# Quarter-array masks, an expert input spread over the attention program, and three bank pairs for the last sums

### Which function is being tuned?

```python
h = _layernorm(x) * (1 + ca) + sa
x = x + ga * _L0_attn_ref(h, ...)            # causal latent attention, 16 heads
h = _layernorm(x) * (1 + cb) + sb
x = x + gb * _L0_ffn_ref(h, ...)             # fp6-quantised linear layer
h = _layernorm(x) * (1 + ca) + sa            # modulation of the second layer from here
x = x + ga * _L1_attn_ref(h, ...)            # causal attention with rotary embedding, 16 heads
h = _layernorm(x) * (1 + cb) + sb
x = x + gb * _L1_ffn_ref(h, ...)
...
# _L1_ffn_ref
mu = jnp.mean(x, axis=0); var = jnp.mean(jnp.square(x - mu), axis=0)     # over all 4096 tokens
xn = (x - mu) * jax.lax.rsqrt(var + BN_EPS) * gamma + beta
q = (xn @ w_q.T).reshape(b, n, 2, h, kd).transpose(2, 0, 1, 3, 4)
sim = jnp.einsum('pbnhd,hkpd->pbnhk', q, keys)
s, i = jax.lax.top_k(sim, k)                 # two sides, then the best 8 of their sums
...
o = jax.nn.gelu(jnp.einsum('bnd,bnhkd->bnhk', inputs, key_in[idx])) * jax.nn.softmax(scores)
return jnp.einsum('bnhk,bnhkd->bnd', o, key_out[idx])
```

### What was edited?

1. The masks: where two 128x128 matmuls wrote one mask for each parity of the heads, each is now written in two pieces by queries (the first 64 with all 128 keys, the last 64 with the last 64 keys). Each piece is a matmul on one 64x64 quarter of the array, and the four pieces of a pair use the four quarters.
2. `expert_input` is taken out. Its statistics, roots and normalising for chunks 0 to 5 go into cycles 277 to 285 of the long program, the turning of all eight chunks into the cycles behind the last sums, and its end (chunks 6 and 7, the statistics over tokens) behind the last cycle. The last phase's output is turned, divided and multiplied in halves, the first of them from cycle 284 on. `h3_t` now lies in memory throughout, and two tables of the long program share its place.
3. The last eight rounds of routed sums use three pairs of banks and three buffers in turn, where there were two.

```diff
+FIRST_OUT = CYCLES - 4
+LAST_OUT = ((CYCLES - 3, CYCLES - 2, CYCLES), (CYCLES + OUT_CYCLE + 1, CYCLES + OUT_CYCLE + 2, CYCLES + OUT_CYCLE + 3))
+H_READY = CHUNKS * (B - 1)
+H_STATS, H_ROOT, H_NORM = CYCLES - 11, CYCLES - 6, CYCLES - 5
+H_TURN = {CYCLES + OUT_CYCLE + c: c for c in range(H_READY + 2)}
+H_LAST = CYCLES + 6
+H_EARLY = 3
...
-        base = PHASE * (B + b + 1) + OUT_AT if b + 1 < B else CYCLES + OUT_CYCLE + 1
+        base = PHASE * (B + b + 1) + OUT_AT
         for u in range(CHUNKS):
-            step = cycle - base - OUT_STEP * u
-            if 0 <= step <= O_ADD:
-                yield b, u, step
+            for step in (O_TURN, O_MUL, O_ADD):
+                if cycle == (base + OUT_STEP * u + step if b + 1 < B else LAST_OUT[u][step]):
+                    yield b, u, step
...
+    if cycle == FIRST_OUT:
+        yield "out_first", QUADS - 1
+    if cycle in H_TURN:
+        yield "h", H_TURN[cycle]
...
+        h_in = [xn, val, even, odd, rnd, rnd_odd, xn, val]
+        bn = (max_parts[:, :, :, :].rearrange("p b a m -> p (b a m)").bitcast(F32)
+              .rearrange("p (n s) -> p n s", s=6))
+        mv, work = scale[:, 0, 0:2], inv[:, 0, 0:3]
...
+                def h_root(first, last, count):
+                    at = slice(R * first, R * last)
+                    pool.wait_ge(h_var, count)
+                    nc.gpsimd.tensor_tensor(k.rstd[:, at], k.tmp[:, 0, at], k.half[:, at], ALU.pow).then_inc(h_rstd, 1)
+
                 for cycle in range(FIRST, LAST):
                     quad, c = cycle // NU, cycle % NU
+                    if cycle == H_ROOT:
+                        h_root(0, H_READY, 1)
...
+                    if cycle == H_LAST:
+                        for c in range(H_READY, NCH):
+                            h_root(c, c + 1, c - H_READY + 2)
+                pool.wait_ge(bn_var, 1)
+                nc.gpsimd.tensor_tensor(work[:, 1:2], work[:, 0:1], k.half[:, 0:1], ALU.pow).then_inc(bn_root, 1)
...
+                def divide_half(job, u):
+                    quad = QUADS - 1
+                    s, g = quad // NG, quad % NG
+                    view = ring(job, u).rearrange("p (n h c) -> p n h c", h=QH, c=32)
+                    over = recip[:, quad % 2, tiles(u), :]
+                    dve.wait_ge(ring_full, job + 1)
+                    nc.vector.reciprocal(over, view[:, :, :, DH]).then_inc(rcp, 1)
+                    dve.wait_ge(rcp, quad + u + 1)
+                    dst = Y[s % 2][:, tiles(u), g * QH * DH:(g + 1) * QH * DH]
+                    nc.vector.tensor_tensor(dst.rearrange("p n (h c) -> p n h c", c=DH), view[:, :, :, 0:DH],
...
+                def h_stats(first, last, count):
+                    at = slice(R * first, R * last)
+                    dve.wait_ge(y_added, last)
+                    link(tile_stats(nc, k, range(R * first, R * last)))
+                    tile_moments(nc, k, link, at, h_var)
+
+                def h_normalise(c, count):
+                    dve.wait_ge(h_rstd, count)
+                    normalise(nc, dve, k, h_in[c], R * c).then_inc(h_norm, 1)
+
+                def h_sums(c):
+                    dve.wait_ge(ring_act, read_count("h", c))
+                    return nc.vector.bn_stats(bn[:, c, :], h3_t[:, h_cols(c)])
+
+                def h_affine():
+                    affine = k.affine
+                    link(nc.vector.bn_aggr(mv[:, :], bn[:, :, :]))
+                    nc.vector.tensor_scalar(work[:, 0:1], mv[:, 1:2], EPS, None, ALU.add).then_inc(bn_var, 1)
+                    dve.wait_ge(bn_root, 1)
+                    link(nc.vector.tensor_tensor(affine[:, 0:1], work[:, 1:2], k.bn_w[:, 0:1], ALU.mult))
+                    link(nc.vector.tensor_tensor(work[:, 2:3], mv[:, 0:1], affine[:, 0:1], ALU.mult))
+                    nc.vector.tensor_tensor(affine[:, 1:2], k.bn_w[:, 1:2], work[:, 2:3], ALU.subtract)
...
+                    if cycle == H_STATS:
+                        h_stats(0, H_READY, 1)
+                    if cycle == H_NORM:
+                        dve.wait_ge(lo_ready, 2 * CHUNKS * PHASES)
+                    if H_NORM <= cycle < H_NORM + H_READY // 2:
+                        for c in range(2 * (cycle - H_NORM), 2 * (cycle - H_NORM) + 2):
+                            h_normalise(c, 1)
+                    if cycle == CYCLES + OUT_CYCLE:
+                        h_stats(H_READY, H_READY + 1, 2)
+                for c in range(H_EARLY):
+                    h_sums(c)
+                h_stats(H_READY + 1, NCH, 3)
+                for c in range(H_READY, NCH):
+                    h_normalise(c, c - H_READY + 2)
+                for c in range(H_EARLY, NCH):
+                    ins = h_sums(c)
+                link(ins)
+                h_affine()
...
+                def h_take(c):
+                    job = JOB["h", c]
+                    scale_c, bias_c = h_gates(c)
+                    act.wait_ge(ring_full, job + 1)
+                    nc.scalar.activation(h3_t[:, h_cols(c)], ring(job, 0), ACT.Identity, bias=bias_c,
+                                         scale=scale_c).then_inc(ring_act, 1)
...
+                HALF = P // 2
+
                 def mask(quad, i):
                     job = JOB["form", quad, i]
                     first = True
                     for pairs, t, k0, w, at in pieces(i):
                         for n in range(len(pairs) if k0 <= t * P < k0 + w else 0):
                             x = at + n * w + t * P - k0
-                            for parity in range(2):
-                                nc.tensor.matmul(ring(job, parity)[:, x:x + P], k.ident16[:, :], k.mask_a[:, :],
-                                                 start=first, stop=False, skip_group_check=True)
+                            for late in range(2):
+                                queries = slice(late * HALF, (late + 1) * HALF)
+                                for parity in range(2):
+                                    rows = slice(HALF, P) if late != parity else slice(0, HALF)
+                                    shift = rows.start - queries.start
+                                    keys = slice(late * HALF, P)
+                                    nc.tensor.matmul(ring(job, parity)[queries, x + keys.start:x + keys.stop],
+                                                     k.ident16[rows, rows],
+                                                     k.mask_a[rows, keys.start + shift:keys.stop + shift],
+                                                     start=first, stop=False, skip_group_check=True)
                             first = False
...
+                def turn_first():
+                    quad = QUADS - 1
+                    job = JOB["out_first", quad]
+                    pe.wait_ge(out_ready, 2 * quad + 1)
+                    free(job)
+                    for n in range(R):
+                        last = nc.tensor.transpose(ring(job, 0)[:, n * P:(n + 1) * P], out_sb[:, n * P:(n + 1) * P],
+                                                   k.ident[:, :])
+                    last.then_inc(ring_full, 1)
...
+                def turn_h(c):
+                    job = JOB["h", c]
+                    pe.wait_ge(h_norm, c + 1)
+                    free(job)
+                    for j in range(R):
+                        last = nc.tensor.transpose(ring(job, 0)[:, j * P:(j + 1) * P], h_in[c][:, j, :], k.ident[:, :])
                     last.then_inc(ring_full, 1)
...
-def expert_input(nc, k, h3_t, affine):
...
-                def pair(it, first, last):
-                    for u in range(2):
-                        if not last:
-
-                            dve.wait_ge(xt_ready, 2 * it + (u + 1))
-                            if u == 0:
-
-                                dve.wait_ge(rstd_ready, it + 2)
-                            normalise(nc, dve, k, xn[u], (2 * it + (u + 2)) * (CH // P)).then_inc(xn_ready, 1)
-                        dve.wait_ge(h_ready, 2 * it + (u + 1))
-                        dve.sem_inc(held, 1)
-                        at = nc.vector.bn_stats(bn[:, bass.ds(2 * it + u, 1), :].rearrange("p a s -> p (a s)"),
-                                                h3_t[:, bass.ds((2 * it + u) * CH, CH)])
...
-    LAST_Y = ((Y_BANK, 1), (SUM_BANKS[2], SUM_BANKS[3] - SUM_BANKS[2]))
+    LAST_SUMS = (SUM_BANKS[0], ACT_BANKS[0], Y_BANK)
+    LAST_Y = ((SUM_BANKS[2], SUM_BANKS[3] - SUM_BANKS[2]), (Y_BANK, 1))
...
-            first = ACT_BANKS[0] if r % 2 else SUM_BANKS[0]
+            first = LAST_SUMS[r % 3]
...
-                    if r >= 2:
-                        act.wait_ge(g_made, BANKS * LAST_W + r - 1)
-                    nc.scalar.activation(high_sums[r % 2][:, :, :], round_tables(r)[:, 0, :, :], ACT.Copy,
+                    if r >= 3:
+                        act.wait_ge(g_made, BANKS * LAST_W + r - 2)
+                    nc.scalar.activation(high_sums[r % 3][:, :, :], round_tables(r)[:, 0, :, :], ACT.Copy,
...
+                        elif r == 2:
```

(90 more changed lines are left out.)

2 lines of the change are left out of this document (1 added, 1 removed).

### What does the profiler show before the change?

The page is one execution under the profiler, slowest core; times in us unless marked ns, Lnnn a source line. Parts: engine busy times, 40 slices in busy tenths (PEclk is TensorE's granted clock), DMA queues, the critical chain, the costliest instruction groups (busy, mean ns, idle before and its releaser), DMA issues. The chain is left out here.

```text
span 1685.2 us, 44961 instructions
## 1 busy us (share of the span) xinstructions
PE 1340.6 (80%) x18054; PEld 655.5 (39%) x18054; DVE 1290.8 (77%) x4158; ACT 922.1 (55%) x1702; POOL 511.8 (30%) x955
## 2 busy tenths in 40 slices
PE   5568998888888888888889989999653766777667
PEld 3323333333333323333333333333222664555656
DVE  1277786886787778678777867775289999999996
ACT  2127677667766665766676767767542223332223
POOL 3314234444553554454343333223300000000000
PEclk9559999999999989999999999999976667787668
DMA  6432212201410221131022122110000000000000
GB/s 155 136 118 94 79 58 86 86 30 66 133 32 30 86 86 43 42 122 52 30 86 92 53 86 86 46 42 2 1 1 1 3 11 10 10 3 10 11 10 15
DMA packets 76461, 90.16 MB, mean 53 GB/s; under 512 B 9165, under 2 KB 56598, under 8 KB 75806
## 3 DMA queue, kind: packets, MB, share of 16 engines
q1 hardware_dynamic: 71786, 84.86, 15.9%
q10 hardware_dynamic: 4468, 2.43, 0.5%
HBM read 46.62 MB, written 39.86 MB: 51 GB/s over the span
## 5 line engine op out<-in xcount | busy, mean ns | idle before, releaser
L1120 ACT ACTIVATE probs<-psum 128x512 f32<-128x512 f32 x1152 | 621.8, 596 | 282.0 <-PE psum L1370 279.1
L957 DVE TENSOR_REDUCE neg_two<-psum 128x2 f32<-128x1024 f32 (+3 forms) x480 | 495.6, 1078 | 164.7 <-PE psum L1327 164.0
L1370 PE MATMUL psum<-qop,kop 112*128 112x512 bf16 (+7 forms) x1536 | 358.3, 334 | 12.2 <-ACT probs L1120 11.8
L880 POOL TENSOR_SCALAR_AFFINE_SELECT probs<-probs 128x256 f32<-128x256 f32 (+1 forms) x640 | 228.1, 363 | 380.6 <-ACT probs L1120 366.9
L1390 PE MATMUL psum<-probs,vop 128*32 128x512 f32 (+3 forms) x3072 | 314.9, 505 | 4.1 <-ACT out_sb L1127 3.5
L957 DVE TENSOR_REDUCE neg_max<-psum 128x2 f32<-128x768 f32 (+3 forms) x224 | 194.1, 915 | 101.6 <-PE psum L1327 101.1
L1327 PE MATMUL psum<-kop,qop 48*128 48x512 bf16 (+3 forms) x1536 | 182.4, 337 | 39.5 <-DVE Y L999 17.6
L1370 PEld LDWEIGHTS psum<-qop,kop 112*128 112x128 bf16 (+1 forms) x1536 | 108.6, 98 | 240.0 <-ACT probs L1120 159.4
L2176 PE MATMUL psum<-x_wts,x_hot_a 64*64 64x16 f16 x7168 | 99.5, 194 | 105.5 <-issue 87.4
L1315 PE MATMUL psum<-mask_a,ident 128*128 128x128 bf16 x1024 | 107.2, 225 | 82.9 <-DVE neg_two L957 41.0
L2176 PEld LDWEIGHTS psum<-x_wts,x_hot_a 64*64 64x64 f16 x7168 | 93.9, 144 | 113.6 <-issue 93.8
(11 more groups left out here) (234 smaller groups left out, 1638.8 us busy)
## 6 DMA issues: line engine op xcount, KB each, us to landing
q_products<-p_parts SPq DMA_DIRECT2D x28, 384.0 KB, 3.3
k_products<-p_parts SPq DMA_DIRECT2D x28, 384.0 KB, 3.7
qop<-q_products SPq DMA_DIRECT2D x64, 144.0 KB
kop<-k_products SPq DMA_DIRECT2D x62, 144.0 KB
qop<-q_products SPq DMA_DIRECT2D x64, 96.0 KB
kop<-k_products SPq DMA_DIRECT2D x62, 96.0 KB
q_products<-p_parts SPq DMA_DIRECT2D x14, 256.0 KB, 3.4
k_products<-p_parts SPq DMA_DIRECT2D x14, 256.0 KB, 3.7
```

What stands on the lines that cost most here:

```text
L880: nc.gpsimd.affine_select(out=block_of, in_=block_of, compare_op=ALU.is_ge, fill=0.0, base=0, pattern=[[0, block_of.shape[1]], [1, P]], ch ...
L957: ins = nc.vector.tensor_reduce(dst, ring_pair(job)[:, :, at:at + len(pairs) * w] .rearrange("p b (i k) -> p b i k", k=w), AX.X, ALU.max, ...
L1120: nc.scalar.activation(probs[:, n % PBUF, :], score[n % SCORES], ACT.Exp, scale=float(DH) ** -0.5).then_inc(exped, 1)
L1370: last = nc.tensor.matmul(score[n % SCORES][:, at:at + wide], kop[quad % OPS][rows, place(h), key * P:(key + 1) * P], qop[quad % OPS][rows ...
```

### How fast was the old version?

| | us |
|---|---|
| median time | 1689.37 |
| profiled execution, its own time | 1686.99 |
| span of its profile | 1685.2 |
| busy in the span: TensorE matmul, VectorE, ScalarE, GpSimd | 1340.6, 1290.8, 922.1, 511.8 |
| 900 to 1000 us: TensorE, VectorE, ScalarE, GpSimd busy | 90.68, 73.56, 70.03, 33.25 |
| 1400 to 1500 us (experts): TensorE, VectorE busy | 71.69, 97.88 |
| VectorE idle before the output divisions at 1185.6 and at 1206.6 | 13.98 and 20.20 |
| `expert_input`: statistics of 8 tiles, root of 8, normalising 4 tiles | 1.65, 1.65, 1.12 |
| `expert_input`: turning 4 tiles, eviction, batch statistics, aggregate | 1.11, 0.78, 0.69, 0.37 |

### What happened to the run time?

Change in run time: -1.4%.

| | before | after |
|---|---|---|
| median time, us | 1690.42 (1688.85 to 1692.61, 4 runs) | 1667.74 (1660.44 to 1669.14, 4 runs) |
| profiled execution and its span, us | 1686.99 and 1685.2 | 1667.28 and 1665.5 |
| busy TensorE, VectorE, ScalarE, us | 1340.6, 1290.8, 922.1 | 1333.3, 1289.4, 921.7 |
| mean granted TensorE clock, of 2.4 GHz | 0.889 | 0.885 |

The ratio of after to before is 0.9856, with a 95% interval of 0.9825 to 0.9888: 22.7 us less by the medians. That is inside the range of 1630 to 1668 us by 0.3 us, with two of the four executions above it, and only a little over half of the 41 us that were forecast.

What follows compares the result with a forecast made beforehand. TensorE (about 88% busy) and VectorE (77%) taking turns on a ring of PSUM banks were taken to bound the long program. 1689.4 - 22 (masks) - 17.5 (expert input) - 2 (last sums) = 1648 us, range 1630 to 1668.

Steps and rivals of the forecast that it cites:

- the three terms: Forecast savings: masks in the long program 22 us, expert input 17.5 us, last gates with three pairs of banks 2 us.
- The step on the expert input: Between X's last update and first use of h: only the last chunk's chain, about 9.6 us, remains of 26.9; minus 17.5 us.
- The step on the masks: Long program: quarter masks cut a pair from 0.134 to 0.07 us, 33 us in all, two thirds on the path; minus 22 us.
- The step on the last sums: Last gates: eight rounds take 13.7 us but hold 11 us of VectorE work; three pairs of banks give minus 2 us.
- The way to the slower side: Masks: quarters don't overlap, a pair streams 384 columns instead of 256, plus 34 us against 19.5 saved, 1704 us; slower 0.03.

### Why was the prediction right in its direction and half of its size?

**The main cause.** Most of the gain of 22.7 us is the expert input, 18.2 us of 19.7 in the two profiles. Before, normalising X, turning it and its statistics over all tokens were a stage of their own, 26.9 us from the last update of X to the first use of h. After, X was normalised for three quarters of the tokens on VectorE and GpSimd while the attention's last sums kept TensorE and ScalarE busy, and 9.1 us are left. With the moved input and the third pair of banks but whole masks the kernel took 1674.6 us against 1693.7 us for the kernel before on the same chip, 19.1 us less; with the new masks alone it took 1685.2 us, 8.6 us less. The two parts add up to 27.7 us where both together gave 22.7 on the first chip; the intervals of the ratios are wide enough for that, and the whole was not run on the second chip.

**That the time fell inside the forecast range is luck in part.** The median of 1667.7 us is 0.3 us below its end, and two of four executions lie above it. One of the three terms came out, of 17.5 us; the other two, of 24 us together, gave 4 to 9 us.

**The step on the expert input held.** It put the end of the chain at 9.6 us and measured 9.1; it gave 2 us for the last update coming earlier and took 1.5 for the first half's output in a busy stretch. Measured from the last copy of maxima: 2.4 us lost before the last eviction of sums (36.2 us instead of 33.8), 2.9 won behind it (6.0 instead of 8.9), 17.7 from the update to h. In all -18.2 against the -17.5 forecast, and 51.4 us from the copy of maxima to h in each of four profiles with the moved input. The parts of the chain came out too: its steps within 0.3 us each, and the hand-overs between them 0.6 us instead of 1.

**The step on the masks failed, 22 us forecast.** The forecast had two terms. The first was the saving of a pair of masks, 0.064 us, so 33 us for 512 pairs, estimated from short matmuls on quarters that followed each other at 11 ns. The measured saving in busy time is 24.1 us, 0.047 us for a pair. The second was that two thirds of it lie on the path; in quads (four heads of one layer and batch, some 34 us) that ran at the full clock, the new masks are worth 0.29 us each, 9 us over the attention, so little more than a third. What the forecast left out is the passage between the full array and its quarters. Where masks follow directly on a scores matmul, the first starts 311 ns behind that matmul's start instead of 220. Four masks save 0.09 us and pay 0.09 us where the group stands alone (they keep 0.04 us at the median of all such groups), two keep nothing and eight 0.11 us; groups before which TensorE waits for VectorE anyway keep what they save. A short quarter matmul of 16 columns in front of whole masks showed the passage by itself: the same 311 ns, 0.17 us more for a group of four masks, and 21.8 us on the kernel for 320 of them. Whether the 0.09 us is the array running empty, or the quarter's weight load that starts only 309 ns behind the scores matmul where a whole mask's ran beside it, these runs do not tell apart.

**The clock took back part of the rest.** In three profiles with quarter masks TensorE ran at 1.2 GHz for 63 to 69 us of the attention loop, in three with whole masks for 45 to 48 us. A quad with 3.4 us of it took 0.8 to 1.2 us more than at 2.4 GHz (39.61 against 38.80, and 39.73 against 38.56 us). What came back of the 9 us in the profiled executions is 4 to 8 us, by the pair of profiles that is compared. By the times, the new masks are worth 7 us (1667.7 against 1674.6 us, across two chips; less if the 3.3 us by which the kernel before was slower on the second chip go off) or 8.6 us (1685.2 against 1693.7 us, one chip), where the profiles show 0.2 to 4.6 us. So the size of the loss to the clock is known only roughly; that quarter masks go with more time at 1.2 GHz is seen in six profiles of six. What the gate reacts to was not tested by itself. The one execution of the changed kernel that took 1660.4 us had a mean granted clock of 0.888, the three at 1667.3 to 1669.1 us one of 0.885. The Trainium skill, TensorE: Matmul & The Clock Gate, section HAM oscillation — how this bites in real kernels, describes a kernel that falls back to 1.2 GHz where its matmuls pause; here TensorE is busy about 88% of the loop, the longest pauses just before the falls of the changed kernel are 0.7 to 2.2 us, and it falls back too.

**The step on the last sums failed, 2 us forecast and none measured** (13.7 us before, 13.8 after). It read eight rounds of 13.7 us with 11 us of VectorE work as a shortage of banks. With three pairs of banks TensorE did run ahead, for 172 matmuls or 2.7 rounds, and then stood for 1.9 to 2.3 us every 128 matmuls and 128 weight loads, with no wait for another engine. The profile of the kernel before had this in it: three pauses of TensorE in these rounds (1.41, 1.02 and 0.71 us) were put down to "issue", 128 matmuls apart. What it stands for is its own instructions: in 15 pauses of 15, in five profiles, the pause ends 1.2 to 1.5 us behind the end of a 16,384-byte packet on the DMA queue that brings instructions, and 2,048 more matmuls and weight loads came with 8 more such packets. With half of the matmuls left out, the same VectorE work took 11.2 us. The Trainium skill, Runtime: NRT & Kernel Launch, section Instruction fetch mechanics, says that instructions arrive in blocks of 256; the period of 256 instructions and the packets agree. It also says that this is mostly hidden; for matmuls that follow each other every 11 ns it is not, and the measurement decides. No run here changed the way in which instructions are brought.

**The way to the slower side** was that the quarters do not overlap. They do: the four pieces of a group's first pair start within 10 ns of each other, and four masks in eight pieces take 0.23 us where they took 0.32. It was the passage in front of them that should have been the rival.

**The sum.** Forecast -22 - 17.5 - 2 = -41.5 us. Measured in the profiled executions: -3.6 (the attention up to its last copy of maxima, with the masks) - 18.2 (input) + 0.0 (last sums), +1.1 in the expert windows and +0.9 in the last output and store, -19.7 us of span. The last two are of the size in which profiles differ: the expert windows take 415.7 to 420.5 us and the end 12.4 to 13.9 us in six. Of the -3.6, 1.4 lie before the first copy of maxima, which comes at 101.8 to 104.7 us in the six.

### What carries over to other kernels?

A stage that stands alone between two long ones because it needs all of the data is worth taking apart: here three quarters of it needed only three of the four batches, and ran on the engines that idled at the end of the stage before. Price it by the chain of its last chunk. A matmul on a part of the array is not only its columns: count how often the stream changes from the full array to the part, and compare that with what the columns save, group by group. And where pauses of TensorE end by "issue" at a fixed count of instructions, look at the packets of the instruction queue: here a third pair of banks did not shorten such pauses, and fewer instructions did.

### What did the runs show of the hardware that was not expected?

- Going from full-array matmuls to one on a 64x64 quarter costs 0.09 us (311 instead of 220 ns, start to start behind a 512-column matmul) in three kernels with quarters against two without, and in front of four whole masks one 16-column quarter matmul costs 0.17 us altogether.
- Matmuls on quarters, each with its weight load, run at 11 ns each in a burst, but only for 128 of them at a time (172 or 236 in the first burst); then TensorE stands, for 1.9 to 2.3 us in the kernel after. All such pauses of over 0.5 us, in these sums and those of the windows before, in six profiles, end 1.2 to 1.6 us behind the end of a 16,384-byte packet on the instruction queue. Sustained, in the kernel after, it is 128 in 3.6 to 3.7 us, 28 ns for a matmul and its load.
- With the masks in quarters (24 us less busy time of TensorE in a loop of 1,070 us) the loop had 63 to 69 us at 1.2 GHz, with whole masks 45 to 48 us, three profiles each. Which property of the quarter masks does it was not tested.
